# Two post-norm layers on eight cores: TensorE's products with the high half of the data issued apart from those with the low half

## The diff under test

Every product whose data come fresh in two halves is cut into a step of high passes (`high`: the data's high half by both halves of the weights), which waits for the high half alone, and a step of the low pass (`low`), which waits for the low half. This is done for the down projections of both FFNs (each of their tiles), and for the first product of a new operand: qkv, the first gate tile of an FFN, `h112`, `lora_b`, the first `pj`, the first `ct`, and `outp`. Between the two steps the order may put steps of other chains. `claim` takes the data's waits and puts them ahead of the bank's wait (behind the keep-awake matmuls for the few tiles that have some). The transposes of `xTh` and `xTl` signal on two semaphores. ACT's silu step loads its table ahead of its wait for the hidden tile, no longer behind it. All the `ORDER` strings and `BANKS` are new.

```diff
 ORDER = {
-    "PE": ("ABAAAAAAAABBBBBBBBHHHHAHHHAAAHAAAAAHHHHHHHHHHHHHBHHHHBHBBBHBBHHHHHHHHBLBLHHHHHHHALHHAHALAAHHLAHAALAH"
+    "PE": ("BABAAAAAAAABBBBBBBHHHHHHAHAAAHHAHAAAAHHHHHHHHHHHHHHHHHHHBHHHBHBBBHHHBHBHHHHHHBHHHHLLBLHHHHLHHHAHHHHH"
...
-half_hi, half_lo, xT_in = both("half_hi", 2), both("half_lo", 2), both("xT_in", 64)
+half_hi, half_lo = both("half_hi", 2), both("half_lo", 2)
+xTh_in, xTl_in = both("xTh_in", 32), both("xTl_in", 32)
...
+            def high(dst, x, w, moving, first):
+                for part in w:
+                    lhs, rhs = (part, x[0]) if moving else (x[0], part)
+                    pe.matmul(dst, lhs, rhs, start=first, stop=False, skip_group_check=True)
+                    first = False
+
+            def low(dst, x, w, moving, last):
+                lhs, rhs = (w[0], x[1]) if moving else (x[1], w[0])
+                return pe.matmul(dst, lhs, rhs, start=False, stop=last, skip_group_check=True)
...
-            def claim(tile):
+            def claim(tile, *data):
+                if tile not in AWAKE:
+                    for signal, n in data:
+                        pe.wait_ge(signal, n)
                 old = banks.before()
                 if old:
                     signal, n = released(old)
                     pe.wait_ge(signal, n)
                 dst = bank[banks.take(tile)]
                 keep_awake(dst, AWAKE.get(tile, 0))
+                if tile in AWAKE:
+                    for signal, n in data:
+                        pe.wait_ge(signal, n)
                 return dst
...
-                    def down(j):
+                    def down_high(j):
                         m, r = rows_of(which, j), (first + j) % HR
+                        pe.wait_ge(h_hi, first + j + 1)
...
+                        for t in range(token_tiles):
+                            cut = slice(t * P, (t + 1) * P)
+                            high(bank[t // 2][:, halves(t)], (hTh[0:m, r, cut], None), (wh[0:m], wl[0:m]), False,
+                                 j == 0 and t % 2 == 0)
+
+                    def down_low(j):
+                        m, r = rows_of(which, j), (first + j) % HR
                         pe.wait_ge(h_lo, first + j + 1)
                         wh, wl = wcols("ed" if which else "wo", j, D)
                         for t in range(token_tiles):
                             cut = slice(t * P, (t + 1) * P)
-                            mm = mm3(bank[t // 2][:, halves(t)], (hTh[0:m, r, cut], hTl[0:m, r, cut]),
-                                     (wh[0:m], wl[0:m]), j == 0 and t % 2 == 0, j == tiles - 1)
+                            mm = low(bank[t // 2][:, halves(t)], (None, hTl[0:m, r, cut]), (wh[0:m], wl[0:m]), False,
+                                     j == tiles - 1)
                         mm.then_inc(down_ok, 1)
...
-                            act.wait_ge(hidden_in, hidden_full[which, u, i, "g"])
                             g = hidden_bank(which, u, i, "g")
                             if which and i == 0:
+                                act.wait_ge(hidden_in, hidden_full[which, u, i, "g"])
...
                             place, free = sg_of(which, u, i)
                             table(SILU_TANH)
+                            act.wait_ge(hidden_in, hidden_full[which, u, i, "g"])
```

More of the change, by code:

```diff
@@ L147 @@
[L147 to L157, removed]
@@ L158 @@
-    "POOL": ("BAAAAHHBHBHHBHHHLAHHHAAHHHHHBLBBLRHHHRHRHAHBHHABHLHHBHHAHLHHLRAAHRHHRHBHBHHHHLHHHHHHHRLTTTTLTRRHHHHH"
-           "HHHHHHTTTTHHTHTHHHHHHHHHHHHHHT"),
-    "SP": "BAWWWWWWWABWWLWWARWLLWBWWBLLRRLRRARLLLLRRRRLRLLRRLLRRTT",
-}
[L162 to L165, removed]
+    "PE": ("BABAAAAAAAABBBBBBBHHHHHHAHAAAHHAHAAAAHHHHHHHHHHHHHHHHHHHBHHHBHBBBHHHBHBHHHHHHBHHHHLLBLHHHHLHHHAHHHHH"
+           "AAAHAAALHHHHLHAHALLHHHHHBHHHHLBBLBBBLLBBBRLRHRHHRHHHRLRHHRHRHHHHLLHHHHHRHHRRHHRHHHRHHHHHHHHHHHHHHHRH"
+           "HLLHLRRHHLHHLLHHLHHLLBHHAHHHHAAAAAAAABLBBLBBLBBBRRLRRLHRHHHHRHRHHHHHRRHLHHHHHHHHLLRRHHHRHHHHRRHHHHHH"
+           "HHHHHHRHHHHHRHHRLLHLHHHHHHLHHHHHHHHHTTHHHHTTLTLTTTTLLTTTTRRRRLLTTLRLRLHRHRHTHHHHHHHHRTRRHHRHHLHRHHHH"
+           "HLHHHHHHHHHHLRHHHHHHHHHHHHRRHHHHHHHHHTHHHTHTTTHTHTTHHTTTTHHHHHHTTHHHHHHHHHHHHHHHHTHHHHHHHTHHHHHHHHHH"
+           "HHHHHHHHHHHHHHHHHHHHHHHHHHHHHHHHHHHHH"),
@@ new lines @@
+    "ACT": ("BAWBAWWWAAWWAABABWWABWAABWABABHHWHAWHWHWAAHBBAAHBAHHBHHHHHHHBAWWAAHHBHWLHAHBWHHAHLBBHLBHHAWHHWHBHAAH"
+           "BLBWWLBBAAHWHLHBWWHAWLBLRABLLLLBBHRLBBALRALHLLLHRLRHLHLHBBHLRHHHHBHLRRRARLALRHHRHRHBRHHHRLRRRHHRRRLH"
+           "RRRRLHHLHLHHBHALAAAARAALLBBLLBABRABALLRHLLHRHHRLLLHLHHLHLLHRBLLBLBHHRBRHHRRHLRHRRRHRHHRRRHHRRRLHRRHH"
+           "LHRHRLHHHHHHHTTLTTTTTLTRTTLRRLTTRLLRLLLHLLHHRTHHLTHLLHRLRRHRLRLRLRHRLHHRHRRHRHLLRRLHRHHHRRRRHHHHHTTH"
+           "THTTTTTTTHHHTTHHHHHHHTHHHHHTHHHHHHHHHHHHHHHH"),
@@ new lines @@
+    "DVE": ("BWAWAWWWBWWAAAAAAAAWBWBWBBAHWAHBBBWBWWHAAHAWHAAHHBHWABAALLWLHLHWLHHWWLLLLABHLBLLBBHBBLALWHLLBLHBLWLW"
+           "RRRLLLAABLHWHBLWWRWAWLAARAHLALLABBRLRLRRLRBRLRLRLRRLLRLRRHRBLHBBRRLBLRBHRLRLLHHLLLLLRLLRLRRLLLHRLLRR"
+           "LRRHRRHRLLRLHRHRRBALLLLLHLRRLRLRRLLRLLRLRRRRHLRHLLLLLABLLRRRRRLRRAARAAAAALALLLBBRRLRRBRRRRLRRLRHRRLB"
+           "LRLLHHLRLRRRRBLHRRLHBBRBLLLLLHLLRHRLRRLRHRRLRRRRHRLHLRLLLHRLRLRRRHRLRLHLLRRLLLLRLHRLLRHRHRLLTTRRRTLT"
+           "RTTLRLLTLTTTLRTRRRRTRTRRRRRRRTTRLLLLRRTRTLHTRTHTRLTTTTTTTLTTTLHLLLLLRHRRLRHRRHLRRHRLRRHHLHLRHHLLLHLR"
+           "LHHLRLHHLRRRRRRHRHRRLRRRHTTHTTHTTHTTTHHTTTTTTTHTHHHHTTTTTHTTTHTTTTTTTTTHHHHHHHHHHHHHHHHHHTTTT"),
@@ new lines @@
+    "POOL": ("BAAAAHHBHBHHBHHHALHHAHAHHHHHBLBBRLHHHRHRHBHAHBHAHLHHABHHHLHHLRAAHRHHRHBHBHHHHLHHHHHHHRTLTTTLTRRHHHHH"
+           "HHHHHHHTTTTHTHTHHHHHHHHHHHHHHT"),
+    "SP": "BAWWWWWWWWABWLWBWALLWWWRWLLARRLRBRRLLLLRRRLRRLLRRLLRRTT",
+}
+BANKS = ("2345673235675423657342326573426573426545245242424572364732462626572356723646456457243653526473562"
+         "5625467235764325746237654234746274653723462562573264376474637542736573472637423675432674563267236"
+         "4726547265742657342653452643742563742753456732456273562735436754362754375643276345764253674253645"
+         "72634572346573246573246573246573")
@@ L572, in a_cols, with y_waits @@
             return slice(s * AT, (s + 1) * AT), slice(s * AN, (s + 1) * AN)
[L574 to L579, removed]
+        def y_waits(u, half):
+            return [(half[s].sem, half[s].at(c, 1)) for s in range(SETS) for c, _, v, _ in a_pieces(s) if v == u]
         def light_bank(u, *tile):
@@ L743, in project, with project_high, project_low @@
                 return mm
+            def project_high(dst, part, width, a, m, rhs, first=True):
+                for k in range(KD):
+                    high(dst, rhs(k), wcols(part, k, width, a, m), True, first and k == 0)
+            def project_low(dst, part, width, a, m, rhs):
+                for k in range(KD):
+                    mm = low(dst, rhs(k), wcols(part, k, width, a, m), True, k == KD - 1)
+                return mm
             def spread(dst, src, tiles):
@@ L761, in chain_a @@
                     for g in range(3):
+                        if g == 0:
+                            dst = claim(("A", h, "qkv", g), (aT_hi[s].sem, aT_hi[s].at(c, 1)))
+                            if c == 0:
+                                pe.wait_ge(piece_lo, g + 1)
+                            for j in range(2):
+                                project_high(dst[:, j * AN:(j + 1) * AN], "qkv", 3 * D, j * P, P,
+                                             lambda k: (aTh[:, k, cols], aTl[:, k, cols]), j == 0)
+                            yield
+                            pe.wait_ge(aT_lo[s].sem, aT_lo[s].at(c, 1))
+                            for j in range(2):
+                                mm = project_low(dst[:, j * AN:(j + 1) * AN], "qkv", 3 * D, j * P, P,
+                                                 lambda k: (aTh[:, k, cols], aTl[:, k, cols]))
+                            mm.then_inc(a_full[s].sem, 1)
+                            yield
+                            continue
                         dst = claim(("A", h, "qkv", g))
-                        if g == 0:
-                            pe.wait_ge(aT_lo[s].sem, aT_lo[s].at(c, 1))
                         if c == 0:
@@ L801, in down @@
                             weights("ed" if which else "wo", u == 0)
+                        wh, wl = wcols("ed" if which else "wo", j, D)
+                        for t in range(token_tiles):
[4 more added lines that the diff above has]
+                        m, r = rows_of(which, j), (first + j) % HR
                         pe.wait_ge(h_lo, first + j + 1)
@@ L820, in chain_h @@
-                            for k in range(KD):
[L821 to L825, removed]
+                            m = rows_of(which, i) + (E1 if which and i == 0 and kind == "g" else 0)
+                            ws = [expert_cols("e" + kind, k, i) if which else
```

(82 more changed lines are left out.)

62 lines of the change are left out of this document (28 added, 34 removed).

## The program it belongs to

```python
# x: (2, 2048, 256), float32; _rms(x) = x * rsqrt(mean(x*x) + eps)
def L0_attn(x):                                # chain A (even and odd pieces), FFN in chain H
    q, k, v = split(_rms(x) @ w_qkv.T, 3)
    q, k = _rms(q), _rms(k)
    w = exp(k)
    y = sigmoid(q) * cumsum(w * v, 1) / (cumsum(w, 1) + 1e-6)
    u, g = split(y @ w_swiglu.T, 2)            # DFF = 1024: 8 hidden tiles of 128
    return x + u * silu(g) @ w_out.T
def L0_ffn(x):                                 # chain B: base + shared LoRA + 2 of 6 routed LoRAs, rank 16
    return x @ W_base + b_base + x @ A_s @ B_s + sum_e(top2_gate[e] * (x @ A_r[e] @ B_r[e]))
def L1_attn(x):                                # chain B, and chain T for the tokens owned
    X = silu(causal_conv4(x @ in_proj.T))      # 512 channels
    dt = softplus(X . dt_w + dt_b)
    s = scan(s * exp(dt * A) + dt * Bp * X)
    return ((Cp * s + Dp * X) * sigmoid(x @ gate_proj.T)) @ out_proj.T
def L1_ffn(x):                                 # chain T routes; chain H: 3 shared + 11 routed hidden tiles
    return shared_swiglu(x) + sum_e(top2_weight[e] * swiglu_e(x))    # 8 experts of 176
for f in (L0_attn, L0_ffn, L1_attn, L1_ffn):
    x = layernorm(x + f(x))
```

## Where the time went without the edit

| what | value |
|---|---|
| time, median of 3 runs | 361.06 us (360.75 to 362.01) |
| profiled execution: its own time | 360.76 us |
| profiled execution: span of the slowest core (core 0) | 358.6 us |
| spans of the eight cores | 354.5 to 358.6 us |
| granted PE clock, core 0 / the other cores | 0.986 / 0.991 to 0.999 |

### One profiled run, no edit

The page is one execution under the profiler, slowest core; times in us unless marked ns, Lnnn a source line. Parts: engine busy times, 40 slices in busy tenths (PEclk is TensorE's granted clock), DMA queues, the critical chain, the costliest instruction groups (busy, mean ns, idle before and its releaser), DMA issues.

```text
span 358.6 us, 7086 instructions; the slowest of 8 cores (354.5 to 358.6 us)
## 1 busy us (share of the span) xinstructions
PE 331.7 (92%) x2514; PEld 235.4 (66%) x2514; DVE 304.0 (85%) x805; ACT 272.0 (76%) x521; POOL 122.4 (34%) x160
## 2 busy tenths in 40 slices
PE   8899989999999999998999889788988999999893
PEld 3766878886776575556876646557656665657782
DVE  4789876898999889888899999989998987995843
ACT  4899979899989986686478779868446988874541
POOL 2015443527113484216313334222462222235133
PEclk9999999999999999999999999899999999999988
DMA  7992056623230030300140013000011100000100
GB/s 158 304 320 79 0 151 212 161 102 112 53 90 0 18 101 3 59 2 0 32 88 2 0 31 89 3 15 15 2 30 31 29 3 0 3 0 2 46 4 15
DMA packets 24955, 21.17 MB, mean 59 GB/s; under 512 B 17832, under 2 KB 23464, under 8 KB 24408
## 3 DMA queue, kind: packets, MB, share of 16 engines
q1 hardware_dynamic: 24920, 20.72, 21.1%
HBM read 15.99 MB, written 0.52 MB: 46 GB/s over the span
## 4 chain that ended last, share of the span: by engine, by line
PE 30%; DVE 26%; ACT 24%; issue 8%; DMA 6%; POOL 4%; SPq 1%; POOLq 0%; ACTq 0%; DVEq 0%
PE bank L712 9%; PE bank L714 8%; PE bank L713 8%; ACT L979 7%; DMA X<-in_wpack_dram 5%; DVE X L1471 4%; ACT hTh L1080 3%; DVE drive L1516 2%; POOL hTl L1633 2%; ACT sg L1071 2%; ACT Wh L987 2%; DVE sg L1424 2%; DVE bn L1241 2%; DVE tok L1254 2%; DMA xTl<-X 1%
## 5 line engine op out<-in xcount | busy, mean ns | idle before, releaser
L1633 POOL TENSOR_TENSOR hTl<-sg,hTh 128x256 f16<-128x256 f32 (+5 forms) x76 | 62.5, 824 | 143.9 <-ACT hTh L1080 143.9
L712 PE MATMUL bank<-yTh,Wh 128*128 128x256 f16 (+1 forms) x192 | 60.0, 312 | 1.5 <-POOL yTl L1624 0.6
L979 ACT ACT_TABLE_LOAD x46 | 59.0, 1283 | 2.3 <-PE bank L714 1.5
L713 PE MATMUL bank<-yTl,Wh 128*128 128x256 f16 (+1 forms) x192 | 59.8, 312 | 0.0
L714 PE MATMUL bank<-yTh,Wl 128*128 128x256 f16 (+1 forms) x192 | 59.7, 311 | 0.0
L712 PE MATMUL bank<-Wh,hTh 128*128 128x256 f16 (+1 forms) x184 | 50.6, 275 | 6.5 <-POOL hTl L1633 6.4
L713 PE MATMUL bank<-Wl,hTh 128*128 128x256 f16 (+1 forms) x184 | 50.6, 275 | 0.0
L714 PE MATMUL bank<-Wh,hTl 128*128 128x256 f16 (+1 forms) x184 | 50.5, 275 | 0.0
L1071 ACT ACTIVATE sg<-bank 128x256 f32<-128x256 f32 (+5 forms) x76 | 32.1, 426 | 22.3 <-PE bank L714 12.6
L1424 DVE SCALAR_TENSOR_TENSOR sg<-bank,sg 128x256 f32<-128x256 f32 (+5 forms) x76 | 35.3, 471 | 12.2 <-PE bank L833 4.4
L1471 DVE SCALAR_TENSOR_TENSOR X<-pj,sm,X 128x256 f32<-128x256 f32 (+1 forms) x72 | 43.2, 611 | 2.5 <-ACT X L1139 1.8
(11 more groups left out here) (182 smaller groups left out, 837.7 us busy)
## 6 DMA issues: line engine op xcount, KB each, us to landing
xa<-in_x_dram SPq DMA_DIRECT2D x8, 256.0 KB, 5.8
mine_y<-in_wpack_dram SPq DMA_DIRECT2D x2, 1024.0 KB, 11.0
pj<-in_wpack_dram SPq DMA_DIRECT2D x1, 1024.0 KB, 9.1
X<-in_wpack_dram SPq DMA_DIRECT2D x1, 1024.0 KB, 12.2
tok<-in_x_dram SPq DMA_DIRECT2D x4, 256.0 KB, 7.3
tok<-in_x_dram SPq DMA_DIRECT2D x2, 512.0 KB, 4.4
drive<-in_wpack_dram SPq DMA_DIRECT2D x1, 1014.0 KB, 15.7
pj<-in_wpack_dram SPq DMA_DIRECT2D x1, 896.0 KB, 8.8
```

The costliest lines, as they stand in the source:

```text
L712: pe.matmul(dst, lhs[0], rhs[0], start=first, stop=False, skip_group_check=True)
L713: pe.matmul(dst, lhs[0], rhs[1], start=False, stop=False, skip_group_check=True)
L979: act.preload_act_table_set(functions)
L1633: pool.tensor_tensor(hTl[0:m, n % HR, 0:cols], sg_of(which, u, i)[0][0:m], hTh[0:m, n % HR, 0:cols], ALU.subtract).then_inc(h_lo, 1)
```

## A guess before measuring

No single engine bounds the kernel: PE, DVE and ACT alternate, with latency ruling behind 330 us. About 2 us from filled waits and 1.2 us at the end make a little over 3 us: 361.1 - 3.3 = 357.8 us, range 352.5 to 362.5 us.

## On the chip

Faster: a run takes 1.4% less time than it did.

| what | before | after |
|---|---|---|
| time, median of 4 runs each, taken together | 361.53 us (360.75 to 362.52) | 356.53 us (355.87 to 357.26) |
| ratio, 95% interval | | 0.9858 (0.9831 to 0.9884) |
| profiled execution: its own time | 360.76 us | 356.89 us |
| profiled execution: spans of the eight cores | 354.5 to 358.6 us | 348.8 to 354.8 us |
| granted PE clock of the cores | 0.986 to 0.999 | 0.976 to 0.996 |

The change saves 5.0 us, 1.4%. For the kernel after this is 349.3 us (13 of 32 core spans). For the kernel before it was 355.9 to 356.8 us on the four chips of the experiments (23 to 77 core spans each).

What follows compares the result with a forecast made beforehand.

Steps and rivals of the forecast that it cites:

- It lets PE work while a low half is made: Waits on hTl, xTl and aTl, 8.6 us in all: about half, some 4 us, gets filled, about 2 us counts.
- DVE is nearly full in the middle: From 215 to 280 us DVE is busy 60.15 of 65 us, so work handed to it gains nothing; about 2 us left.
- Of the 8.6 us that can be reached, 6.4 us are waits on hTl.: PE's reachable waits in the old trace: 6.4 us on hTl, 1.3 us on xTl, 0.9 us on aTl.
- At the end it is surer: Some four tiles of the last FFN: 0.44 us of subtraction covered in each, at most 1.8 us, taken as 1.2 us.
- PE can run the next tile's matmul under the subtraction.: Last FFN: PE runs the high passes and the next tile's matmul under the 0.44 us of hTl.
- The small waits give some tenths.: Table load ahead of ACT's wait, data waits ahead of the bank's: some tenths, taken back by the split steps' additional waits.
- The strongest way to the other side is the new order: DVE or ACT may stand for later steps; two sets of five 0.6 us waits end at 364 us; slower 0.22.
- the clock of a core may sink: More, finer PE steps may let a core's clock sink as in the last stretch; shares the slower chance of 0.22.

## Review

### Why the prediction was right in its time and wrong in its sum

**The main cause.** The kernel became 5.0 us faster (361.53 to 356.53 us) because of the split and the newly merged order together; neither brought anything that shows by itself. The cores that kept a granted clock of 0.99 or more ("full-clock cores" below) show this best, by their median span: 349.3 us in the kernel after, 355.9 to 356.8 us in the kernel before, depending on the chip. With the split alone, put inside the steps of the old order, they took 356.2 us for 356.8 us. With the new order and no split they took 362.2 us for 356.6 us, and the kernel 370.75 us for 361.62 us. With the new order and the high passes ahead of the wait for the low half, inside one step, they took 349.7 us for 356.7 us, which is all of the gain. The last two differ only in which half the high passes wait for, and PE's waits are 27.6 us in the one and 15.1 us in the other (20.6 us in the kernel before). In every engine the next step of a fixed string waits, whatever else is ready. The new strings put PE's products at places where the high half is there and the low one isn't yet, and the passes on the high half cover what is left.

**"It lets PE work while a low half is made; 8.6 us can be reached, half of it fills idle time, about 2 us of that counts."** This step failed as it was put, for the old order. The split alone cut PE's wait on `hTl` from 6.4 us to 0.5 us, and the wait on `hTh` that took its place was 2.6 us, so the mechanism is real; but all waits of PE stayed at 20.3 us for 20.6 us, because PE then stood at other steps. The 2 us exist only after the strings were merged again. In the new order the split is worth much more than the old waits say: without it the full-clock cores take 12.9 us longer (362.2 us for 349.3 us). The 8.6 us of waits in the old trace were no bound on it. That the old order had been merged so as to avoid such waits would explain this, but isn't shown. The reason for counting only 2 us, that DVE is nearly full in the middle, was not fixed either: DVE was busy for 6.7 us less in the new order.

**"Of the 8.6 us that can be reached, 6.4 us are waits on hTl."** The larger part didn't hang on them. With the down projections alone deprived of the split the new order gave 353.1 us on full-clock cores, with all products deprived 362.2 us: 9.1 us hang on the first product of each fresh operand (qkv, the first gate tile, `h112`, `lora_b`, `pj`, `ct`, `outp`; waits on `xTl`, `aTl`, `hwl`) and 3.2 us on the 76 down projections. The split was taken away in this order only, and on different chips, so the shares are rough.

**"At the end it is surer: 4 x 0.44 us at most, I take 1.2 us."** Somewhat too high, by its price for one tile. From the first `hTl` of the last group of owned tokens to its last there are 11.3 us for 11.8 us, and 0.3 us more are won behind it: 0.8 us. The chain still runs `hTh`, `hTl` (0.44 us), low pass; the subtraction isn't hidden, and only the two high passes left it, so a tile saves 0.23 us (1.63 us for 1.86 us from one `hTh` to the next) and not 0.44 us. Ahead of this group the gain was 4.9 us, where the prediction counted 2 us: 1.8 us by the head of the fifth unit and 2.5 us from the head of the first owned group to that of the last.

**"PE can run the next tile's matmul under the subtraction."** Interleaving wasn't where the gain lay. With high and low passes inside one step, nothing between them, the kernel was as fast (356.11 us, and 349.7 us on full-clock cores, for 349.3 us). The low passes must only not stand too early: pulled up to the place of the high ones they cost 10 us (366.08 to 367.32 us).

**"The small waits give some tenths."** Borne out as no more than that: with both put back the runs took 355.56 and 357.77 us, beside 355.87 to 357.26 us.

**"The strongest way to the other side is the new order, and the clock of a core may sink."** The order's part didn't come true: DVE waited 44.7 us for 42.9 us and ACT 70.2 us for 74.0 us, and the new order carries the gain together with the split. The clock's part is open. 13 of 32 core spans of the kernel after kept a clock of 0.99 or more; of the kernel before it was seven of eight in the profiled execution and 23 of 56 to 42 of 56 elsewhere, depending on the chip. The full-clock cores gained 6.6 to 7.5 us and the kernel's time 5.0 us, so some 2 us seem to have gone back to the clock here. But on the chip with 23 of 56 the two versions as fast as the kernel after had 27 of 64, the same share, and the one with both passes in the low step took 356.11 us for 364.07 us of the kernel before there, 8.0 us less. In one profiled execution of one program, core 4 at 0.996 took 348.8 us and core 2 at 0.979 took 354.7 us. The Trainium skill ("TensorE: Matmul & The Clock Gate", section "HAM oscillation — how this bites in real kernels") says that gaps in PE's work bring its clock down in the middle of a kernel. The trace agrees in part: on core 2 the clock fell to 0.56 behind a stretch with PE busy 3.35 of 5 us; but core 4 kept 1.00 behind one with 2.70 of 5 us.

So 356.5 us lies near the 357.8 us forecast partly by luck, by two errors that offset each other: too much was expected of the split under the trace's waits, and nothing of the new order, which was named only as a danger. That the order alone had done it is as wrong: without the split it made the kernel 2.4% slower.

What isn't shown: how fast a newly merged order would be that was made for products without the split. Here the order was merged for the split, and its loss without it doesn't say that no other merge would help. Nor is it shown how much of the gain goes through DVE, which was busy for 6.7 us less in the new order with the same instructions: on its own this isn't enough, as DVE was also busy for 4.3 us less in the new order with no split (298.8 us), which was slower than the kernel before.

### What to carry to other kernels

In a kernel whose engines run fixed, merged orders, a shorter dependency has two values: what it saves in the old order (here nothing that shows, although it removed waits of 6.4 us), and what it brings together with a new merge (here 5 us). Measure them apart, by the change in the old order and the new order without the change, before either is called the cause. The waits in the old trace say neither, and a wait that vanishes from one line has to be looked for in the sum over all lines of its engine.

Orders of different engines are one plan: PE's old string, with the split inside its steps, under the others' new strings cost 4.7%.

### What the runs showed of the hardware

The granted clock of cores in one execution of one program differs: 0.976 to 0.996 among the eight, with spans of 354.8 to 348.8 us. In the profiled executions the kernel with 6.5 us less PE waiting had six cores below 0.99 and the kernel before one; on another chip the shares were alike, so that the change lowers the clock isn't shown.

In the new order DVE was busy for 296.32 us, in the old one for 303.05 us (the two full-clock cores compared above), with 805 instructions in both. The split in the old order left it at 303.3 us, and all versions in the new order had 296 to 301 us, the slow ones too, so it goes with the order and isn't enough for a gain. The traces show where part of it lies: a DVE instruction can take up to three times as long while POOL subtracts. Kernel before, core 1:
```profile
316.32 0.34 DVE L1526 SCALAR_TENSOR_TENSOR mine_y<-X,Dh,drive 128x128 f32<-128x128 f32 x1
...
318.41 1.06 DVE L1526 SCALAR_TENSOR_TENSOR mine_y<-X,Dh,drive 128x128 f32<-128x128 f32 x1
318.41 0.91 POOL L1633 TENSOR_TENSOR hTl<-sg,hTh 128x384 f16<-128x384 f32 x1 [3.07 <-ACT hTh L1080]
```
Among the DVE instructions of which a line has at least four of one shape, 17 took over 0.1 us more than the median of their kind in the kernel before, and each of the 17 overlapped a POOL instruction (of all of them 190 of 445 did); together they took 8.2 us more. In the kernel after there were 11, again all with an overlap, with 4.3 us. Which overlaps do this, and how much of the kernel's gain comes by it, wasn't tested.

The Trainium skill ("PSUM — Partial Sum Buffer", section "Engine vs sequencer instructions") states that matmuls start and complete in program order. The runs agree, in what such an order costs: with the low passes early in PE's order, PE did nothing for 4.6 us until `aTl` came, and no matmul that stood behind it was taken ahead.
